# Cross-attention in a decoder kernel: queries and keys projected per block, scores over 64 rows

### What does this kernel compute?

```python
q = (query_sequence @ Wq + bq).reshape(b, tq, H, DQ)
kv = key_value_sequence @ Wkv + bkv
k = kv[..., :H * DK].reshape(b, tkv, H, DK)
v = kv[..., H * DK:].reshape(b, tkv, H, DV)
scores = jnp.einsum('bqhd,bkhd->bhqk', q, k) / jnp.sqrt(jnp.float32(DK))
scores = jnp.where(key_value_padding_mask[:, None, None, :], neg_inf, scores)
...
attn = jax.nn.softmax(scores, axis=-1)
out = jnp.einsum('bhqk,bkhd->bqhd', attn, v).reshape(b, tq, H * DV)
return out @ Wo + bo
```

### Which lines change?

The per-head product of Wq and Wk and the transposes for it are gone. The high and low parts of Wq and Wk are made in the prologue; per pair of tiles, each block of two heads gets its queries (VectorE adds the bias) and its keys (ScalarE scales), and a score is a product over 64 rows, even heads in the upper, odd heads in the lower half of the array. The context is transposed and rounded for a pair of tiles at once, one step ahead; the first pair in the prologue.

```diff
# GpSimd
             def step(q, s):
...
-                    pool.wait_ge(act_ctxt, t.n(2, 2))
-                    tt(ctxt_lo[t.slot], ctxt[t.slot][:, :], f32(ctxt_hi[t.slot]), ALU.subtract).then_inc(pool_ctxlo, 1)
+                if q * ATT_SLOTS + s in range(1, NT - 1, 2):
+                    context_rest(q * ATT_SLOTS + s + 1)
...
+            context_rest(0)
             att_steps(step)
# ScalarE
+            def context_rounded(n):
+
+                act.wait_ge(pe_ctxt, n // 2 + 1)
+                for part in (ctxt, ctxt_hi):
+                    activation(part[:, pair_cols(n)], bank(6)[:, 0:2 * P], ACT.Copy).then_inc(act_ctxt, 1)
...
-            for k in range(4):
-                act.wait_ge(pe_g, k // 2 + 1)
-                for g in (g_hi, g_f32):
-                    activation(g[:, four_heads(k), :], bank(k % 2).rearrange("p (h d) -> p h d", h=4), ACT.Copy, scale=DK ** -0.5).then_inc(act_ghi, 1)
...
+            activation(wq_hi, wq_nat, ACT.Copy).then_inc(act_whi_qk, 1)
+            activation(wk_hi, wk_nat, ACT.Copy).then_inc(act_whi_qk, 1)
+            act.wait_ge(pe_bq, 1)
+            activation(bq_t[:, :], bank(0)[:, 0:HP], ACT.Copy).then_inc(act_bq, 1)
+            context_rounded(0)
             act.wait_ge(in_wv, 48)
             activation(wv_hi, wv_nat, ACT.Copy).then_inc(act_wvhi, 1)
...
-                    for h in range(2):
-                        last = activation(zq[:, :, 2 * k + h, :], bank(k % 4)[:, h * 4 * S:(h + 1) * 4 * S].rearrange("p (b q) -> p b q", b=4),
-                                          ACT.Identity, bias=g_b[:, 2 * k + h:2 * k + h + 1])
-                    last.then_inc(act_z, 1)
+                    activation(kt[:, k:k + 2, :].rearrange("p c q -> p (c q)"), bank(k % 4), ACT.Copy, scale=DK ** -0.5).then_inc(act_z, 1)
# VectorE
-                tt(g_lo[:, four_heads(k), :], g_f32[:, four_heads(k), :], f32(g_hi[:, four_heads(k), :]), ALU.subtract).then_inc(dve_glo, 1)
+                tt((wq_lo, wk_lo)[k], (wq_nat, wk_nat)[k], f32((wq_hi, wk_hi)[k]), ALU.subtract).then_inc(dve_wlo, 1)
...
-                    tt(zq[:, :, 2 * k:2 * k + 2, :], bank(k % 4).rearrange("p (h b q) -> p b h q", h=2, b=4),
-                       g_b[:, 2 * k:2 * k + 2].unsqueeze(1).unsqueeze(3).broadcast_to([P, 4, 2, S]), ALU.add).then_inc(dve_zq, 1)
+                    tt(qt[:, k - 1:k + 1, :], bank(k % 4).rearrange("p (c q) -> p c q", c=2),
+                       over(bq_t[:, k - 1:k + 1], [P, 2, 2 * P], 2), ALU.add).then_inc(dve_zq, 1)
# TensorE
-            weights_transposed()
+            query_bias()
             for c in range(2):
                 back(c)
                 transform(c + 2)
-                g_product(c)
             back(2)
-            g_bias()
             back(3)
+            pe.wait_ge(dve_s1, 3 * NG - 3)
+            context_transposed(0)
             x1_transposed(0)
 
             pe.wait_ge(dve_x1lo, 1)
-            pe.wait_ge(dve_glo, 4)
-            pe.wait_ge(act_gb, 1)
+            pe.wait_ge(dve_wlo, 2)
+            pe.wait_ge(act_bq, 1)
             pe.wait_ge(pool_wvlo, 1)
-            pe.wait_ge(dve_s1, 3 * NG - 3)
+            pe.wait_ge(pool_ctxlo, 1)
...
                             for i in range(2):
-                                cols = t.cols(P, 2 * P)
-                                last = split(bank(k % 4)[:, i * 2 * P:(i + 1) * 2 * P], (g_hi[:, 2 * k + i, :], g_lo[:, 2 * k + i, :]), (x1t_hi[:, cols], x1t_lo[:, cols]))
+                                block = slice((k // 2 * 2 + i) * P, (k // 2 * 2 + i + 1) * P)
+                                tokens = t.cols(P, 2 * P) if k % 2 else pair_cols(n)
+                                w, v = ((wq_hi, wq_lo), (x1t_hi, x1t_lo)) if k % 2 else ((wk_hi, wk_lo), (ctxt_hi, ctxt_lo))
+                                last = split(bank(k % 4)[:, i * 2 * P:(i + 1) * 2 * P], [part[:, block] for part in w], [part[:, tokens] for part in v])
...
                         for h in range(H):
-                            last = mm(bank(2 + b)[(h % 2) * S:(h % 2 + 1) * S, (h // 2) * S:(h // 2 + 1) * S], zq[:, 2 * (s % 2) + b, h, :],
-                                      ctxt[t.slot][:, b * S:(b + 1) * S], start=True, stop=True)
+                            rows = slice(h % 2 * DK, (h % 2 + 1) * DK)
+                            last = mm(bank(2 + b)[(h % 2) * S:(h % 2 + 1) * S, (h // 2) * S:(h // 2 + 1) * S], qt[rows, h // 2, tokens], kt[rows, h // 2, tokens], start=True, stop=True)
```

More of the change, by code:

```diff
@@ L122, in decoder @@
         wq_nat, wk_nat = att_a[:, 0:H * DK], att_a[:, H * DK:2 * H * DK]
-        g_f32 = att_a[:, 0:2 * H * DK].rearrange("p (h d) -> p h d", h=H)
-        w_t = att_a[:, 2 * H * DK:].rearrange("p (w c d) -> p w c d", w=2, c=HP)
         sm = [att_a[:, s * H * S:(s + 1) * H * S].rearrange("p (h b k) -> p h b k", b=2, k=S) for s in range(ATT_SLOTS)]
@@ L133, in decoder @@
         att_d = sb("att_d", [P, 4 * H * S])
-        zq = att_d[:, :].rearrange("p (b h q) -> p b h q", b=4, h=H)
+        qt, kt = (att_d[:, i * HP * 2 * P:(i + 1) * HP * 2 * P].rearrange("p (c q) -> p c q", c=HP) for i in range(2))
         y_sb = att_d[:, 0:TG]
@@ L139, in decoder @@
         first = (att_d[:, i * P:(i + 1) * P] for i in range(15))
-        c_nat, c_t, ang, turns, trig, gamma, beta, mp, kt, kg, kb = (next(first) for _ in range(11))
+        c_nat, c_t, ang, turns, trig, gamma, beta, mp, kn, kg, kb = (next(first) for _ in range(11))
         mag, powers = mp[:, 0:S], mp[:, S:P]
-        kern_t, kern_gamma, kern_beta = kt[0:S, :], kg[0:S, :], kb[0:S, :]
+        kern_t, kern_gamma, kern_beta = kn[0:S, :], kg[0:S, :], kb[0:S, :]
         kf = att_d[:, 11 * P:15 * P].rearrange("p (a d) -> p a d", a=4)
@@ L153, in decoder @@
         x1t_hi, x1t_lo = parts[:, 0:T], parts[:, T:2 * T]
-        g_hi = parts[:, 2 * T:3 * T].rearrange("p (h d) -> p h d", h=H)
-        g_lo = parts[:, 3 * T:4 * T].rearrange("p (h d) -> p h d", h=H)
+        wq_hi, wq_lo, wk_hi, wk_lo = (parts[:, 2 * T + i * H * DK:2 * T + (i + 1) * H * DK] for i in range(4))
         wv_hi, wv_lo = (parts[:, 4 * T + i * H * DK:4 * T + (i + 1) * H * DK] for i in range(2))
         at0 = 4 * T + 2 * H * DK
-        ctxt_hi = [parts[:, at0 + s * P:at0 + (s + 1) * P] for s in range(ATT_SLOTS)]
-        ctxt_lo = [parts[:, at0 + (ATT_SLOTS + s) * P:at0 + (ATT_SLOTS + s + 1) * P] for s in range(ATT_SLOTS)]
+        ctxt_hi, ctxt_lo = (parts[:, at0 + i * ATT_SLOTS * P:at0 + (i + 1) * ATT_SLOTS * P] for i in range(2))
         def weight(n, count, low):
@@ L176, in decoder @@
         x2t_hi, x2t_lo = sb("x2t_hi", [P, T], F32R), sb("x2t_lo", [P, T], F32R)
-        bq_nat, bq_t, g_b = sb("bq_nat", [HP, P]), sb("bq_t", [P, HP, 2]), sb("g_b", [P, H])
+        bq_nat, bq_t = sb("bq_nat", [HP, P]), sb("bq_t", [P, HP])
         wo_sb, bv_b = sb("wo_sb", [P, HP, D]), sb("bv_b", [P, H * DK])
@@ L182, in decoder @@
         ctx_sl = [sb(f"ctx{s}", [P, D]) for s in range(ATT_SLOTS)]
-        ctxt = [sb(f"ctxt{s}", [P, P]) for s in range(ATT_SLOTS)]
+        ctxt = sb("ctxt", [P, ATT_SLOTS * P])
         late = cst[:, const_cols["dft_re"][0]:]
@@ L238, in decoder @@
         pool_init, dve_k, act_k, pe_k, pool_xb, pool_c, act_xn, dve_stat1, pool_r1, pe_dft = sems("pool_init dve_k act_k pe_k pool_xb pool_c act_xn dve_stat1 pool_r1 pe_dft")
-        dve_z, pool_z, pe_y, dve_s1, dve_stat2, pool_c2, pool_r2, act_x1, pool_x1b, pe_wt = sems("dve_z pool_z pe_y dve_s1 dve_stat2 pool_c2 pool_r2 act_x1 pool_x1b pe_wt")
-        act_wt, pe_g, act_ghi, dve_glo, pe_gb, act_gb, pe_x1t, act_x1hi, dve_x1lo = sems("act_wt pe_g act_ghi dve_glo pe_gb act_gb pe_x1t act_x1hi dve_x1lo")
+        dve_z, pool_z, pe_y, dve_s1, dve_stat2, pool_c2, pool_r2, act_x1, pool_x1b, pe_bq = sems("dve_z pool_z pe_y dve_s1 dve_stat2 pool_c2 pool_r2 act_x1 pool_x1b pe_bq")
+        act_whi_qk, dve_wlo, act_bq, pe_x1t, act_x1hi, dve_x1lo = sems("act_whi_qk dve_wlo act_bq pe_x1t act_x1hi dve_x1lo")
         act_wvhi, pool_wvlo, dve_maskb, pe_ctxt, act_ctxt, pool_ctxlo, pe_z, act_z, dve_zq, pe_v = sems("act_wvhi pool_wvlo dve_maskb pe_ctxt act_ctxt pool_ctxlo pe_z act_z dve_zq pe_v")
@@ L267, in tiles @@
             return slice(c * TPG, (c + 1) * TPG)
-        def four_heads(k):
-            return slice(8 * (k // 2) + k % 2, 8 * (k // 2) + 8, 2)
         def att_steps(step):
@@ L291, in cols, with pair_cols, weights_until @@
                 return bass.ds(self.n(width), count or width)
+        def pair_cols(n):
+            return slice(n % ATT_SLOTS * P, (n % ATT_SLOTS + 2) * P)
         WEIGHT_GROUPS = ((0, 4), (4, 4), (8, 2), (10, 4), (14, 4), (18, 4), (22, 4), (26, 4), (30, 4), (34, 2))
         WEIGHTS_AT = {5: (0,), 6: (1,), 7: (2,), 8: (3,), 9: (4,), 14: (5,), 15: (6,), 16: (7, 8), 17: (9,)}
+        def weights_until(n):
+            return sum(len(ks) for at, ks in WEIGHTS_AT.items() if at < n)
         def weights_of(n, part, do):
@@ L381, in _ @@
```

(104 more changed lines are left out.)

### What did one profiled run look like?

How to read it: one execution, slowest core, us unless ns; L and a number is a source line. 1 busy time by engine, 2 the same in 40 slices (tenths; PEclk the granted TensorE clock), 3 DMA queues, 4 the chain that set the end, 5 groups by cost and what they waited for, 6 DMA issues and landing times.

```text
span 407.9 us, 9343 instructions
## 1 busy us (share of the span) xinstructions
PE 351.7 (86%) x3665; PEld 285.1 (70%) x3665; DVE 302.1 (74%) x649; ACT 219.8 (54%) x450; POOL 238.1 (58%) x266
## 2 busy tenths in 40 slices
PE   0499787999999999898998969989679879999991
PEld 0355576899999889798897959767346456776760
DVE  3879767667666778978879765685898968888951
ACT  3445547453555635345253655756374667686761
POOL 0499827463636647155251665586555667897891
PEclk9999699999999999999999979999798989999997
DMA  3992000000000000000000000000000000000000
GB/s 75 336 290 56 7 8 8 8 8 4 8 8 8 8 3 15 2 8 2 3 2 2 2 2 2 2 1 2 0 1 0 2 19 8 2 27 0 2 27 26
DMA packets 11853, 10.12 MB, mean 25 GB/s; under 512 B 1401, under 2 KB 10402, under 8 KB 11810
## 3 DMA queue, kind: packets, MB, share of 16 engines
q1 hardware_dynamic: 11810, 9.53, 8.2%
HBM read 8.48 MB, written 1.05 MB: 23 GB/s over the span
## 4 chain that ended last, share of the span: by engine, by line
PE 48%; DVE 28%; POOL 9%; ACT 7%; issue 5%; DMA 1%; SPq 1%; DVEq 0%; ACTq 0%; POOLq 0%
PE psum L1084 6%; PE psum L1085 6%; PE psum L1086 6%; PE psum L1368 5%; PE psum L1328 5%; POOL att_a L523 3%; PE psum L1221 3%; DVE cst L1012 3%; DVE cst L1066 3%; PE psum L1223 3%; PE psum L1222 3%; PE psum L1245 2%; PE psum L1336 2%; DVE att_a L1064 2%; PE psum L1379 2%
## 5 line engine op out<-in xcount | busy, mean ns | idle before, releaser
L486 POOL TENSOR_TENSOR parts<-nat,parts 128x512 fp32r<-128x512 f32 x48 | 61.9, 1302 | 19.1 <-ACT parts L639 13.7
L1084 PE MATMUL psum<-parts 128*128 128x256 f32 (+1 forms) x160 | 52.7, 329 | 9.6 <-DVE att_d L998 6.2
L617 ACT ACTIVATE att_d<-psum 128x512 f32<-128x512 f32 x63 | 37.7, 598 | 29.0 <-PE psum L1086 28.2
L1086 PE MATMUL psum<-parts 128*128 128x256 f32 (+1 forms) x160 | 49.9, 312 | 0.0
L1085 PE MATMUL psum<-parts 128*128 128x256 f32 (+1 forms) x160 | 49.9, 312 | 0.0
L956 DVE TENSOR_TENSOR att_d<-psum,att_d 128x512 f32<-128x512 f32 x55 | 37.9, 690 | 15.6 <-ACT att_d L617 15.4
L506 POOL TENSOR_TENSOR lnst<-lnst,eps 128x1 f32<-128x1 f32 x16 | 3.1, 192 | 74.5 <-DVE lnst L1033 74.5
L1221 PE MATMUL psum<-parts 128*128 128x512 f32 x72 | 40.0, 555 | 4.4 <-DVE att_d L932 2.8
L523 POOL TENSOR_TENSOR att_a<-att_a,cst 128x1024 f32<-128x1024 f32 x16 | 30.5, 1909 | 22.3 <-DVE cst L1066 22.3
L676 ACT ACTIVATE att_b<-psum 128x1024 f32<-128x1024 f32 x16 | 16.4, 1025 | 46.2 <-PE psum L1336 46.2
L1084 PEld LDWEIGHTS psum<-parts 128*128 128x128 f32 x160 | 31.6, 197 | 13.5 <-DVE att_d L998 9.0
(11 more groups left out here) (251 smaller groups left out, 915.9 us busy)
## 6 DMA issues: line engine op xcount, KB each, us to landing
x_sb<-x SPq DMA_DIRECT2D x4, 256.0 KB, 7.1
ctx<-ctx SPq DMA_DIRECT2D x16, 64.0 KB, 1.8
out<-att_d SPq DMA_DIRECT2D x4, 256.0 KB, 2.3
cst<-consts SPq DMA_DIRECT2D x1, 560.0 KB, 7.5
att_a<-L_xattn_Wq SPq DMA_DIRECT2D x1, 512.0 KB
att_a<-L_xattn_Wkv SPq DMA_DIRECT2D x1, 512.0 KB
att_c<-L_xattn_Wkv SPq DMA_DIRECT2D x1, 512.0 KB, 6.9
bv_b<-L_xattn_bkv SPq DMA_DIRECT2D x1, 512.0 KB, 8.0
```

What stands on the lines that cost most here:

```text
L486: tt(in_lo[c % 3], inner_sl[c % IN_SLOTS], f32(in_hi[c % IN_SLOTS]), ALU.subtract).then_inc(pool_inlo, 1)
L617: activation(relu_sl[c % 3], bank(h_bank(g, c)), ACT.Relu).then_inc(act_relu, 1)
L1084: mm(out, w[0], v[0], start=True, stop=False)
L1086: return mm(out, w[0], v[1], start=False, stop=True)
```

### How long did it take before?

| | |
|---|---|
| median of 3 runs | 411.67 us (410.69 to 412.04) |
| the profiled execution, its span | 409.71 us, 407.9 us |
| TensorE busy | 351.7 us (86%) |
| VectorE busy | 302.1 us (74%) |
| GpSimd busy | 238.1 us (58%) |
| ScalarE busy | 219.8 us (54%) |
| TensorE busy, 0 to 40 / 40 to 60 / 60 to 80 us | 23.65 / 15.68 / 16.82 us |
| TensorE busy, 80 to 160 us / 160 to 220 us | 78.55 us / 55.07 us |
| granted TensorE clock, 40 to 60 us / 60 to 220 us | 0.83 / 1.00 of full |

### Did it help?

The edit cost 2.0% of the run time.

The kernel takes 419.7 us after the change (median of 4 runs, 418.57 to 420.13) and 411.51 us before (4 runs, 410.69 to 412.04): a ratio of 1.0199, 95% interval 1.018 to 1.0217, slower by 8.2 us. The profiled executions lie further apart, 407.9 against 418.3 us of span: that of before took 409.71 us, under the median of its kernel, that of after 420.13, over it.

What follows compares the result with a forecast made beforehand. It took TensorE to bound the kernel between about 70 and 225 us; 411.7 + 9.4 - 4.5 - 2 was put at about 414.5, taken as 414.2 us, 8 times in 10 between 408.5 and 418.5.

Steps and rivals of the forecast that it cites:

- The direction and the chain: Prologue: context rounded ahead of value weights and normalization, low part behind GpSimd's last statistics, first projection waiting; slower 0.60.
- The size of the delay: First projection, at 46.90 before, waits for the context's low part, ending near 56.3: 9.4 us lost.
- the work gone from the prologue: Prologue: weight transposes, per-head products and copies leave, but GpSimd's spectrum work sets the pace, so little counts.
- The first projections: Start of projections: may meet less of the other engines' work, so 414.2 taken instead of about 414.5.
- The scores: TensorE's scores: from 35.0 us with 128 rows to the value product's rate, 30.5; 4.5 us gained.
- The copies of the keys: ScalarE: one activation per key bank instead of two, taking most of the projections' 2.9 us wait; about 2 gained.
- TensorE as the bound of the steps: Between about 70 and 225 us TensorE is busy nearly all the time; work taken from it shortens the run.
- The strongest way to the other side: Scores: diagonal quadrants let two matmuls overlap further, halving the 30.5 us; kernel ends near 400; faster in all 0.24.

### Why was the prediction right in direction and wrong in size?

I forecast 414.2 us: a first projection 9.4 us late, less 4.5 us that the scores and about 2 us that the copies of the keys would give back (the terms add up to 414.6, where I wrote about 414.5), and 0.3 us less for quicker first projections. It took 419.7 us against 411.51 before. The step that failed is the gain: 6.5 us were put against the delay, and from tile 2 to tile 15 the steps became 0.4 us shorter in the changed kernel, and 1.0 us shorter in the kernel whose first context pair was prepared early.

The main cause of the loss: the change puts the first pair of the context on the path to the first projection, behind other work on ScalarE, VectorE and GpSimd. TensorE starts projecting at 57.07 us in place of 46.90, and the kernel ends that much later in the trace (418.3 against 407.9 us of span; 8.2 us by the medians). With the context pair transposed early and its low part taken before the last statistics, the first projection started at 47.41 us and the kernel took 408.84 us, against 419.7 as changed and 411.18 before. The old kernel with nothing but a first projection 4.9 us later took 415.68 us, 4.5 more.

*The direction and the chain: right.* I said that ScalarE would round the context ahead of the value weights and the normalization, that GpSimd would take its low part behind the last statistics, and that the first projection would wait for it. Two runs separate its halves: with the order on GpSimd alone put right the kernel took 413.67 us, 6.0 less than as changed; with the early transposes as well it took 408.84, another 4.8 less.

*The size of the delay: 9.4 us predicted, 10.2 measured.* The first context transposes came at 44.31 us, and not at 43.2. GpSimd's last spectrum passes took 3.46 us, against 2.50 before, because VectorE's subtraction for the low part of a weight, now 128x1024 at once and 2.06 us long, ran beside them; so the last inverse transform came 1.1 us later. The line of the kernel before:

```profile
38.80 2.50 POOL L424 TENSOR_TENSOR maskb<-maskb 128x512 f32<-128x512 f32 x2
```

After the change an earlier pair of these passes without such a neighbour, at 27.23 us, took 2.49 us as well. That the work gone from the prologue would count for little was right: the passes begin at 38.92 us, against 38.80.

*The first projections: wrong.* I took the delay 0.3 us down because they might meet less work of the other engines. They took longer: from the first projection to the first scores 9.03 us, against 8.31 before. TensorE had idled before them at half clock, and the first 23 matmuls ran at it, 4.9 us long. In the kernel before, half clock covered 3.4 us of them; 1.5 us more at half speed is 0.75 us of work by my estimate, about the 0.72 us between 9.03 and 8.31. The windows of the kernel before (first row) and after the change (each row: the stretch, its length, busy time and instructions of PE, PEld, DVE, ACT and POOL, granted clock, DMA share, GB/s):

```profile
48.20:51.60 3.40, 3.40 (x19) 3.40 (x18) 2.50 (x4) 1.38 (x4) 3.24 (x5) 0.51 0.07 19
```

```profile
49.20:57.00 7.80, 0.00 (x0) 0.00 (x0) 4.86 (x12) 2.09 (x5) 4.18 (x5) 0.50 0.00 0
57.00:62.00 5.00, 4.93 (x23) 4.96 (x24) 0.69 (x1) 1.19 (x2) 0.00 (x0) 0.50 0.01 3
62.00:66.00 4.00, 3.22 (x27) 3.02 (x26) 2.08 (x3) 1.20 (x2) 0.00 (x0) 1.00 0.00 0
```

A granted clock of 0.50 is 1.2 GHz, 1.00 is 2.4 GHz. The Trainium skill, page "TensorE: Matmul & The Clock Gate", section "Part 1: The HAM clock gate", says that the throttled state is the default and that activity releases it; this trace agrees.

*The scores: wrong, the first of the two terms that failed.* I expected scores over 64 rows to run like the product with the values, 30.5 us in place of 35.0, because both are 64x64 tiles: 4.5 us gained. They held TensorE for 34.9 us, and with the value product beside them fourteen tiles took 54.6 us in place of 56.9, 2.3 us less. The size of the tile does not set the pace alone: in the value product neighbours share the rows and change the column half, in the new scores they change both. The scores of one tile, standing alone, took 2.08 us before and after the change, and 1.91 us, the value product's time, once they were ordered so that neighbours share the rows.

*The copies of the keys: wrong, the second.* One activation per bank in place of two was to take most of the 2.9 us that projections waited for ScalarE. It freed ScalarE of 8.0 us (26.3 to 18.3), and the wait stayed at 2.5 us, while that for VectorE rose from 2.8 to 4.4. My reading, which no run tested: banks are emptied by ScalarE and VectorE in turn, behind the softmax work that stands ahead in their programs, and a shorter copy does not move that work.

*TensorE as the bound of the steps: too simple.* I read its nearly full busy time there as saying that work taken from it shortens the run. From the row maxima of tile 2 to those of tile 15 the kernel before took 159.6 us, that after 159.2, and that with the early context 158.6; in the trace of the changed kernel the granted clock was 0.58 from 202 to 206 us, in that with the early context 1.00 from 200 to 210 us. With the scores ordered by rows, which frees another 3.1 us of TensorE, it was 158.1. This stretch in the kernel before, with the early context, and with the scores by rows (columns as above):

```profile
77.75:237.35 159.60, 152.38 (x2460) 141.42 (x2456) 122.09 (x264) 77.90 (x170) 80.55 (x93) 1.00 0.02 6
```

```profile
77.51:236.10 158.59, 150.52 (x2455) 140.30 (x2447) 122.41 (x264) 71.77 (x133) 78.99 (x86) 1.00 0.02 5
```

```profile
89.95:248.04 158.09, 147.66 (x2444) 137.06 (x2440) 122.35 (x263) 72.19 (x134) 79.14 (x86) 1.00 0.02 5
```

TensorE's busy time fell by 1.9 and by 4.7 us, its idle time rose from 7.2 us to 8.1 and 10.4, and the stretch became 1.0 and 1.5 us shorter. So of the 6.5 us of gains in the sum, the steps gave 0.4 to 1.0: TensorE was spared less than I had put, and part of what it was spared came back as waiting. With the gains left out, the prediction's own delay gives 411.7 + 9.4 = 421.1 us, beside 419.7 measured.

The strongest way to the other side, two score matmuls overlapping until the time of the scores halves, did not happen: 2.08 us a tile, as before.

### What carries over to other kernels?

When a change makes an operand be needed earlier, follow every engine's program order up to it, and not only the work that makes it: here the operand took GpSimd 0.72 us, and one place in the order cost 6.0 us. A start that is late is paid in full where a long pipeline behind it has no slack, as with the first projection held back in the old kernel. Work taken from the busiest engine of that pipeline is paid back only in part where that engine then waits longer for others: here 4.7 us less work on TensorE, with the scores by rows, made the steps 1.5 us shorter. And a matmul's pace is read from one with the same neighbours, not from one with the same shape.

### What did the runs show of the hardware?

An operation on 128x4 elements took GpSimd 2.16 us after the change and in the kernel before as well, where the same line takes 0.20 us elsewhere: it began 0.17 us after a VectorE pass of 2.26 us and ended with it. The two lines after the change, then that of before:

```profile
52.31 2.26 DVE L822 SCALAR_TENSOR_TENSOR maskb<-v,cst 128x2048 f32<-128x2048 uint8 x1
52.48 2.16 POOL L404 TENSOR_TENSOR rs<-mv,eps 128x4 f32<-128x4 f32 x1 [3.48 <-DVE mv L721]
```

```profile
47.58 2.16 POOL L407 TENSOR_TENSOR rs<-mv,eps 128x4 f32<-128x4 f32 x1 [1.11 <-DVE mv L728]
```

The Trainium skill, page "SBUF — State Buffer", section "SBUF: two separate sides", says that the two engines share a pair of ports; where VectorE's operation has two inputs in SBUF and GpSimd's reads SBUF, the one that starts first holds the pair for its whole instruction and the other is blocked; this trace agrees (52.31 + 2.26 = 54.57 us, 52.48 + 2.16 = 54.64 us).

The granted clock also fell later, and not in every trace. In the kernel with the scores by rows TensorE was busy for 1.98 us of the 4 from 78 to 82 us, in the kernel as changed for 1.99; the next 4 us ran at 0.57 of full clock in the first (first two rows) and at 1.00 in the second:

```profile
78.00:82.00 4.00, 1.98 (x15) 1.57 (x13) 2.68 (x4) 2.03 (x3) 3.02 (x2) 1.00 0.00 0
82.00:86.00 4.00, 4.00 (x18) 3.42 (x17) 2.49 (x6) 0.60 (x1) 1.91 (x1) 0.57 0.00 0
```

```profile
78.00:82.00 4.00, 1.99 (x15) 1.58 (x14) 2.69 (x4) 2.00 (x3) 3.13 (x2) 1.00 0.00 0
82.00:86.00 4.00, 4.00 (x41) 3.52 (x42) 3.34 (x7) 1.03 (x3) 1.90 (x1) 1.00 0.00 0
```

From the row maxima of tile 1 to those of tile 2, 13.37 us passed in the first and 11.83 in the second. With the low part of the first context pair moved ahead on GpSimd the clock fell there too, and 13.22 us passed. So a fall of the clock moved these traces by 1.4 to 1.5 us. There is one trace of each kernel, and whether chance or the small differences in their code set it off is not shown.
